# Convolutions and a truncated Fourier layer: shifted copies on DMA, the inverse transform in fp32 with its frequency axes exchanged, engine orders rewritten

## The edit

Five things change at once.

- `copy_ob` (both images) and `copy_ga` (second image) become DMAs in the queue of the sync engine; the loads of the mixing weights, now in 18 pieces, stand between them.
- The inverse transform is fp32: no halves, no scale, hence no `squares`, `gram_products`, `mixed_norm`, `mixed_scale`, `z_low`, `d_low`. `dsel` goes into the products as it is.
- In the mixing weights and in `u` the frequency axes are exchanged. The row step of the inverse transform now works on the other axis, and its result `z` is the moving operand of the column step, which holds the waves as weights.
- The first reciprocal root of the statistics is one GpSimd `pow` instead of seven VectorE instructions.
- The list of every engine is written out in a new order. The lists call halves of a convolution block, the second kernel build comes before the first, and two of the first low halves move from GpSimd to VectorE.

```diff
-            def copy_ob(k, s):
-                dve.wait_ge(ol_done, s * sum(OPARTS) + sum(OPARTS[:k + 1]))
-                a, b = groups(k)
-                c = max(a, 1)
-                nc.vector.tensor_copy(o_b[0:64, :, c - 1:b - 1, 1:W + 1], o_a[0:64, :, c:b, 1:W + 1])
-                nc.vector.tensor_copy(o_b[64:128, :, a:b, 1:W + 1], o_a[64:128, :, a:b, 1:W + 1]).then_inc(ob_done, 1)
+            def copy_ga(n):
+                sp.wait_ge(*GL[1][n])
+                a, b = GN[1][n]
+                sp.dma_start(g_a[0:64, :, a:b], g_b[0:64, :, a:b]).then_inc(ga_copied[n], 16)
+                sp.dma_start(g_a[64:128, :, a + 1:b + 1], g_b[64:128, :, a:b]).then_inc(ga_copied[n], 16)
+
+            def copy_ob(n, s):
+                first, last = OB[n]
+                sp.wait_ge(ol_done, s * sum(OPARTS) + sum(OPARTS[:last]))
+                a, b = groups(first)[0], groups(last - 1)[1]
+                c = max(a, 1)
+                sp.dma_start(o_b[0:64, :, c - 1:b - 1], o_a[0:64, :, c:b]).then_inc(ob_copied[s][n], 16)
+                sp.dma_start(o_b[64:128, :, a:b], o_a[64:128, :, a:b]).then_inc(ob_copied[s][n], 16)
...
+            load_x(0)
+            load_consts(0)
+            load_consts(1)
+            load_tables()
+            load_weights(1)
+            load_small()
+            load_weights(0)
+            load_x(1)
+            load_corners(0, 8)
...
-                terms = [(d_hl[:, 0], rows_t[:, 0]), (d_hl[:, 0], rows_t[:, 1]), (d16, rows_t[0:96, 2]), (d_hl[:, 1], rows_t[:, 0])]
+                terms = [(dsel, first_t), (last, last_t[0:QB])]
                 for n, (waves, rhs) in enumerate(terms):
...
-                                ins = nc.tensor.matmul(zr_ps[k % 3][at:at + LP, S * H * o:S * H * (o + 1)], waves[:, 4 * k + 2 * o + q], rhs[:, l],
+                                ins = nc.tensor.matmul(zr_ps[k % 3][at:at + LP, S * W * o:S * W * (o + 1)], waves[:, 4 * k + 2 * o + q], rhs[:, l],
...
-                for s in range(S):
-                    for o in range(2):
-                        for n, (a, b) in enumerate(PAIRS):
-                            for q in range(2):
-                                rows = slice(64 * q, 64 * q + 64)
-                                ins = nc.tensor.matmul(ps[q][:, SLOT[s], o], (z_hi, z_lo)[a][rows, 2 * k + o, H * s:H * s + P], cols_t[rows, b],
-                                                       start=(s == 0 and o == 0 and n == 0), stop=(s == S - 1 and o == 1 and n == len(PAIRS) - 1))
...
+                for q in range(2):
+                    rows = slice(64 * q, 64 * q + 64)
+                    nc.tensor.matmul(zc_ps[(2 * k + q) % 5][0:H, 0:4 * W], second_t[rows], z[rows, 2 * k:2 * k + 2].rearrange("p o n -> p (o n)"),
+                                     start=True, stop=True).then_inc(i2_ps, 1)
...
-            warm(2, bank[4])
+            warm(4, bank[4])
             logits(0)
             weight_sums()
-            warm(5, bank[4])
+            warm(3, bank[4])
+            warm(2, bank[4])
+            kernels(1, 0)
             kernels(0, 0)
-            warm(3, bank[4])
-            kernels(1, 0)
...
-            gram_products(61, n_gram)
-            mixing()
-            warm(7, zr_ps[0])
+            warm(7, zr_ps[2])
+            bank_products(0, 0)
...
+            bank_products(4, 1)
+            last_row_products()
             rows_back(0)
             rows_back(1)
...
```

More of the change, by code:

```diff
@@ L65 @@
 _at = 0
-for _name, _n in (("wave", 2 * NW), ("pick", 2 * 4 * P), ("rows", 3 * 2 * S * H), ("cols", 2 * W)):
+for _name, _n in (("wave", 2 * NW), ("pick", 2 * 4 * P)):
     F16_CONSTS[_name] = (_at, _at + _n)
@@ L69, with conv_fourier_kernel @@
 N16 = _at
+NBACK = 2 * 2 * S * W + H
 def groups(k):
     return CG * k, min(CG * k + CG, G)
-def conv_fourier_kernel(nc, x, corners, weights, small, consts, tables, x2_dram, out):
+def conv_fourier_kernel(nc, x, corners, weights, small, consts, tables, back, x2_dram, out):
     with ExitStack() as ctx:
@@ L197, in conv_fourier_kernel @@
         pick_t = table("pick").rearrange("p (h v m) -> p h v m", h=2, v=4)
-        rows_t = table("rows").rearrange("p (t l n) -> p t l n", t=3, l=2)
-        cols_t = table("cols").rearrange("p (t m) -> p t m", t=2)
+        first_t, last_t = (bck[:, 2 * S * W * n:2 * S * W * (n + 1)].rearrange("p (l n) -> p l n", l=2) for n in range(2))
+        second_t = bck[:, 4 * S * W:]
         eb = sml[:, 0:2 * EB].rearrange("p (v e) -> p v e", v=2)
@@ L294, in _, with load_consts @@
[L294 to L300, removed]
+            def load_consts(n):
+                at = (slice(0, N_EARLY), slice(N_EARLY, N32))[n]
+                sp.dma_start(cst[:, at], consts[:, at]).then_inc(const_ld[n], 16)
@@ new lines, in load_weights, with load_small, load_tables, load_corners @@
+            def load_weights(v):
+                sp.dma_start(wx[:, v, :, 1:1 + KH], weights[:, v]).then_inc(weights_ld[v], 16)
+            def load_small():
+                sp.dma_start(sml[:], small).then_inc(small_ld, 16)
+            def load_tables():
+                sp.dma_start(tab[:], tables).then_inc(tab_ld, 16)
+                sp.dma_start(bck[:], back).then_inc(back_ld, 16)
+            def load_corners(first, last):
+                for v, a, b in CORNERS[first:last]:
+                    sp.dma_start(corn[:, v, a:b], corners[v, :, a:b]).then_inc(corner_ld, 16)
@@ L317, in reload_x2 @@
                     sp.dma_start(res[s][:, cols], x2_dram[s].rearrange("n c m -> n (c m)")[:, cols]).then_inc(res_ld[s], 16)
+            load_x(0)
[7 more added lines that the diff above has]
+            load_corners(0, 8)
+            load_corners(8, 9)
+            copy_ob(0, 0)
+            copy_ob(1, 0)
+            load_corners(9, 10)
+            copy_ob(2, 0)
+            copy_ob(3, 0)
+            load_corners(10, 11)
+            copy_ga(0)
+            copy_ga(1)
+            load_corners(11, 13)
+            load_corners(13, 14)
+            copy_ob(0, 1)
+            copy_ob(1, 1)
+            copy_ob(2, 1)
+            copy_ob(3, 1)
             store_x2(0)
+            load_corners(14, 16)
             reload_x2(0)
+            load_corners(16, 17)
+            load_corners(17, 18)
             store_x2(1)
             reload_x2(1)
-            for a, b in OUT:
-                store_out(sp, a, b)
+            store_out(sp, 0, 2)
+            store_out(sp, 2, 4)
+            store_out(sp, 4, 5)
+            store_out(sp, 5, 6)
+            store_out(sp, 6, 7)
+            store_out(sp, 7, 8)
             sp.wait_ge(out_st, 16 * len(OUT))
@@ L392, in _ @@
                 nc.gpsimd.tensor_tensor(dst, out_copies[:, n].rearrange("n (s m) -> n s m", s=S), dst, ALU.add).then_inc(out_pool, 1)
+            root()
+            g_low(0, 2)
+            g_low(0, 3)
+            o_low(0, 0)
+            o_low(1, 0)
+            o_low(2, 0)
+            o_low(3, 0)
+            o_low(4, 0)
+            g_low(1, 1)
+            o_low(0, 1)
+            o_low(1, 1)
+            o_low(2, 1)
+            o_low(3, 1)
+            clear_last()
+            o_low(4, 1)
+            add_residual(0)
+            add_residual(1)
+            add_residual(2)
+            add_residual(3)
+            normalise2(3)
+            normalise2(4)
+            normalise2(5)
+            clear_d()
+            final_add(0)
+            final_add(1)
+            final_add(2)
+            final_add(3)
         @block.scalar
@@ L452, in normalise2 @@
                 if s == 0:
-                    for low in GL[1][1:]:
+                    for low in GL[1]:
                         act.wait_ge(*low)
@@ L483, in _ @@
             U_PARTS = ((0, 0, 0), (3, 0, 3), (5, 1, 1), (6, 1, 2))
[L485 to L492, removed]
-                nc.scalar.activation(u_room[:, room:room + b - a], corn_flat[:, a:b], ACT.Square, accum_out=square_sums[:, n:n + 1]).then_inc(squares_done, 1)
             def u_out(s, parts):
-                act.wait_ge(squares_done, len(SQUARES) - 1)
                 act.wait_ge(u_ps, 2 * s + 1)
@@ L546, in _ @@
             normalise(0, 1)
-            gate_exps(0)
             g_high(0, 1)
+            g_high(0, 2)
             normalise(0, 2)
-            g_high(0, 2)
+            g_high(0, 3)
+            residual(0, 0)
             normalise(0, 3)
-            g_high(0, 3)
-            for k in range(NCH):
-                relu(k, 0)
+            relu(0, 0)
+            relu(1, 0)
+            relu(2, 0)
+            relu(3, 0)
+            residual(0, 1)
+            relu(4, 0)
             normalise(1, 0)
@@ L559, in _ @@
             g_high(1, 1)
-            residual(0)
-            residual(1)
-            for k in range(3):
-                relu(k, 1)
-            squares(0)
+            residual(1, 0)
+            residual(1, 1)
+            relu(0, 1)
+            relu(1, 1)
+            relu(2, 1)
             relu(3, 1)
-            squares(1)
+            normalise2(0, (0, 8))
```

(288 more changed lines are left out.)

405 lines of the change are left out of this document (156 added, 249 removed).

## What the kernel has to compute

```python
gate = softmax(pooled @ gate_w.T + gate_b)
kw1 = einsum('be,eoihw->boihw', gate, experts_w1) + conv1_w      # kw2, kb1, kb2 likewise
out1 = relu(per_sample_conv3x3(x, kw1, kb1))
L0 = x + per_sample_conv3x3(out1, kw2, kb2)
...
X = einsum('bcnm,in,jm->bcij', x, Px_f, Pt_f)                    # 33 x 33 modes of 96 x 96
out_kept = einsum('bcij,coij->boij', X, R)
L1 = real(einsum('boij,in,jm->bonm', out_kept, Px_i, Pt_i))
...
x = x + L0(gn(x)); x = x + L1(gn(x))
```

## The kernel as it stood

| | |
|---|---|
| median of 3 runs | 130.94 us (130.61 to 131.87) |
| profiled execution, its own time | 130.95 us |
| its span on the slowest core | 128.9 us |
| mean granted TensorE clock on that core | 0.955 |
| busy: TensorE, VectorE, ScalarE, GpSimd | 98.2, 101.2, 76.6, 37.2 us |
| DMA | 20.63 MB, mean 160 GB/s |

### One profiled run, no edit

The page is one execution under the profiler, slowest core; times in us unless marked ns, Lnnn a source line. Parts: engine busy times, 40 slices in busy tenths (PEclk is TensorE's granted clock), DMA queues, the critical chain, the costliest instruction groups (busy, mean ns, idle before and its releaser), DMA issues.

```text
span 128.9 us, 4085 instructions; the slowest of 8 cores (124.7 to 128.9 us)
## 1 busy us (share of the span) xinstructions
PE 98.2 (76%) x1721; PEld 68.4 (53%) x1721; DVE 101.2 (79%) x250; ACT 76.6 (59%) x132; POOL 37.2 (29%) x48
## 2 busy tenths in 40 slices
PE   0005738999993999999768999999978990999620
PEld 0003504455653466555425569999967951888510
DVE  3356698689999999989999779996796699489560
ACT  4003991039655997299649899998951942326600
POOL 6000274004651070048683460750000000001730
PEclk9999999999999599999999999999999999689975
DMA  3999999999999800019400006993075000003785
GB/s 82 204 272 298 333 335 343 317 316 329 332 334 328 295 20 5 0 40 222 106 5 0 0 0 174 255 246 78 0 204 166 7 5 0 5 0 105 213 251 174
DMA packets 13617, 20.63 MB, mean 160 GB/s; under 512 B 7072, under 2 KB 11680, under 8 KB 12576
## 3 DMA queue, kind: packets, MB, share of 16 engines
q1 hardware_dynamic: 13600, 20.38, 53.2%
HBM read 15.66 MB, written 4.72 MB: 158 GB/s over the span
## 4 chain that ended last, share of the span: by engine, by line
PE 40%; DVE 36%; ACT 7%; DMA 6%; issue 5%; POOL 2%; SPq 1%; DVEq 0%; POOLq 0%; ACTq 0%
PE bank L1000 11%; PE bank L1053 6%; PE bank L1202 6%; DMA xin<-in_x 6%; PE bank L1083 4%; PE bank L1067 4%; DVE o_room L735 4%; PE bank L1224 3%; DVE o_room L736 3%; DVE bst L647 3%; DVE u L800 2%; DVE norm L842 2%; DVE bst L752 2%; ACT wx L509 2%; DVE wx L828 2%
## 5 line engine op out<-in xcount | busy, mean ns | idle before, releaser
L1000 PE MATMUL bank<-o_room,kern 128*64 128x480 f16 (+1 forms) x90 | 20.7, 383 | 0.4 <-DVE o_room L736 0.4
L1001 PE MATMUL bank<-o_room,kern 128*64 128x480 f16 (+1 forms) x90 | 20.8, 384 | 0.0
L345 POOL TENSOR_TENSOR o_room<-o_room 128x480 f16<-128x480 f32 (+3 forms) x16 | 12.6, 790 | 22.3 <-ACT o_room L441 21.6
L1000 PE MATMUL bank<-g_a,kern 128*64 128x480 f16 x90 | 18.9, 367 | 0.0
L1001 PE MATMUL bank<-g_b,kern 128*64 128x480 f16 (+1 forms) x90 | 18.2, 359 | 0.0
L439 ACT ACTIVATE o_room<-bank,kb,wsc 128x480 f32<-128x480 f32 (+2 forms) x12 | 7.9, 680 | 13.0 <-PE bank L1001 13.0
L1000 PEld LDWEIGHTS bank<-o_room,kern 128*64 128x64 f16 x90 | 9.8, 115 | 8.9 <-issue 3.6
L1000 PEld LDWEIGHTS bank<-g_a,kern 128*64 128x64 f16 x90 | 9.7, 109 | 7.1 <-issue 0.3
L392 POOL TENSOR_TENSOR o_room<-t_hl,o_room 96x384 f32<-96x384 f32 x4 | 3.9, 994 | 32.4 <-ACT t_hl L539 32.4
L340 POOL TENSOR_TENSOR g_b<-norm,g_b 128x576 f16<-128x576 f32 (+1 forms) x5 | 7.3, 1459 | 20.0 <-ACT g_b L409 20.0
L1001 PEld LDWEIGHTS bank<-g_b,kern 128*64 128x64 f16 x90 | 9.7, 109 | 0.3
(11 more groups left out here) (146 smaller groups left out, 253.5 us busy)
## 6 DMA issues: line engine op xcount, KB each, us to landing
corn<-in_corners SPq DMA_DIRECT2D x6, 1088.0 KB, 20.3
corn<-in_corners SPq DMA_DIRECT2D x2, 1360.0 KB, 31.8
xin<-in_x SPq DMA_DIRECT2D x6, 384.0 KB, 7.6
x_scratch<-xin SPq DMA_DIRECT2D x8, 288.0 KB, 4.9
o_room<-x_scratch SPq DMA_DIRECT2D x16, 144.0 KB, 3.0
out<-o_room SPq DMA_DIRECT2D x2, 576.0 KB, 4.3
out<-o_room SPq DMA_DIRECT2D x4, 288.0 KB, 3.8
tab<-in_tables SPq DMA_DIRECT2D x1, 609.0 KB, 16.7
```

The source lines that it names most:

```text
L345: nc.gpsimd.tensor_tensor(dst[p0:p1, 1, a:b, 1:W + 1], o32[p0:p1, k, g0:g0 + b - a], dst[p0:p1, 0, a:b, 1:W + 1], ALU.subtract).then_inc(o ...
L1000: nc.tensor.matmul(ps[0:64, 0:ng[0] * W], left[:, wp, d, :], lo[:, gp, a:a + ng[0], d:d + W], **edge)
L1001: ins = nc.tensor.matmul(ps[64:128, 0:ng[1] * W], right[:, wp, d, :], hi[:, gp, a:a + ng[1], d:d + W], **edge)
```

## Timing with the edit

Change in run time: +7.6%.

The kernel takes 140.56 us (139.98 to 141.25, 4 runs), against 130.9 before. The ratio is 1.076, 95% interval 1.066 to 1.086: slower by 9.7 us. The forecast was 125.0 us, and its range ended at 129.5. The ratio and the medians of the experiments leave out executions in which one die ran slower than the other; 140.56 us is the median of all four (the two undisturbed ones took 140.79 and 141.25). The profiled execution took 140.79 us; its span on the slowest core is 139.0 us, and the mean clock of that core 0.878 (before: 0.955).

What follows compares the result with a forecast made beforehand. TensorE was taken to set most of the order, with VectorE beside it almost without a gap. 130.9 - 1.5 - 4 - 3 + 5.4 - 0.9 - 1.5 = 125.4 us; predicted 125.0 us, range 120.5 to 129.5.

Steps and rivals of the forecast that it cites:

- the price of the inverse transform: Inverse transform: eight dearer fp32 steps cost 5.4 us more, less 0.9 us given back from the old slow start.
- strongest way to slower: Column products of a step don't overlap (another 5 us) and DMA copies arrive late (2 to 3 us): near 133 us.
- The fp32 steps themselves: Inverse transform: a new row step takes 1.37 us, two overlapping column products about 0.7, against 0.78 and 0.62 before.
- The gap ahead of the inverse transform: Before the inverse transform: scale and halves vanish, selection starts as soon as its bank is ready, 3 us gained.
- The start and the middle: First convolution without second kernel build ahead: 1.5 us; 38 to 47 us stretch and mixed-value scale, copies on DMA: 4 us.
- The smaller backlog at the end: End of the kernel: VectorE loses the low halves, so its backlog there shrinks by about 1.5 us.

## Review

### Why the prediction was wrong

**The main cause.** The kernel became slower by 9.7 us because TensorE ran most of the new fp32 inverse transform at 1.2 GHz. It stood idle for 2.2 us ahead of it, the granted clock fell to 0.50 at about 108.5 us and rose again only at about 125.5 us, though the engine was busy in all of that time. The kernel before had the idle stretch (3.1 us) and the fall too, but its clock was back after 3.4 us: what is new is how long the low clock lasts. Two runs show the two halves of this. With 11 warming products in the idle gap the clock never fell: 133.84 us instead of 140.56. With the gap left as it was, but the products of the last frequency row reading 128 partitions (120 against zeros) instead of 8, the clock fell on three cores of eight and rose again after about 3.4 us: 132.74 us. On those three cores the transform took 19.2 us, against 26.7 to 28.3 on the seven cores of the changed kernel where the clock fell. So without the gap the clock doesn't fall, and once it has fallen a stretch in which half of the products use 8 partitions keeps it down. The old fp16 steps, of 96 and 128 partitions in the row step, had come out of the same dip in 3.4 us.

**The ledger.** On the slowest cores of the two profiles the transform starts 2.5 us earlier than before; its fp32 steps cost 4.9 us more at the high clock (18.9 us on the one core that kept it, against 14.0), and the low clock adds 7.8 (26.7 against 18.9); the end behind the last product is 0.1 shorter. That makes 10.1 us, the difference of the spans (139.0 and 128.9). The runs give the same sizes: the fp32 transform put alone into the kernel before costs 5.0 us with the clock held (135.71 against 130.7), and with the last row's products on 128 partitions the changed kernel is 7.8 us faster (140.56 against 132.74, about 1 us of which is the shorter row step, 8 x 0.13). What is left between these two runs, 132.74 - 135.71 = -3.0 us, is the copies on DMA and the new orders, with that 1 us of the row step in it, so about -2 for themselves. It is a difference of two runs, not a run of its own, and can't be split between the copies and the orders.

**The step that failed first: the price of the inverse transform.** It was forecast to take 4.5 us more (5.4 for eight dearer steps, less 0.9; all terms together gave 125.4 us, and 125.0 was forecast), and it took 12.7 us more (26.7 against 14.0). It was priced at the high clock throughout, and the slow start of the old one (3.22 us for three row steps instead of 2.34) was booked as 0.9 us that would come back. That slow start was the warning. Between 110 and 114 us the old kernel had a granted clock of 0.54 to 0.60 after an idle gap of 3.1 us, and the new list takes the seven warming products away from that place and still leaves a gap there, of 2.2 us. The prediction counted a gap as time only, and never as a cause of what follows it. Its strongest way to slower (column products that don't overlap, late copies) named neither the clock nor the partitions; two overlapping column products took 0.82 us, and late copies showed one wait of 1.9 us.

**The fp32 steps themselves** were forecast at 1.37 and 0.70 us and took 1.57 and 0.82 at the high clock, 8 x 0.32 = 2.6 us more in all. The kernel builds from which 1.37 came have products of 128 partitions; with 128 partitions in all products the row step took 1.44. The Trainium skill, "TensorE: Matmul & The Clock Gate", section "Why this matters for your kernels", holds that a single product of 32 partitions takes the time of one of 128. No run here times such a product alone: a whole row step with 8 partitions in half of its products was slower by 0.13 us than one with 128 in all, and what counted far more was the clock.

**The gap ahead of the inverse transform** was forecast to shrink by 3 us and shrank by 2.5: from the last mixing product to the first row step 4.7 us before (1.6 of it warming products), 2.2 after. This step was right in its size.

**The start and the middle** were forecast to give 5.5 us. The first convolution starts 1.0 us earlier (24.9 instead of 25.9), the last product of the convolutions 1.9 us earlier (74.8 instead of 76.7), but the mixing starts at 94.3 instead of 94.5, so nearly all of it was gone by then. The clock is at 0.50 from about 37 to 43.5 us, after a 1.9 us wait for a shifted copy (the kernel before had 3.4 us of low clock in that stretch), and from about 78 to 84.5 us, where products of the mixing weights with themselves used to stand in the waits. That their removal brings the second dip is borne out by the fp32 transform put alone into the kernel before, which leaves them out: seven cores of eight had a low clock there, none in the kernel before. Filling these two gaps as well kept the clock at 1.00 there and gained nothing (134.26 against 133.84 us with the last gap alone filled), and a new dip opened at about 90 to 95 us. Why this stage gives back what the convolutions win is not settled. One lead is in the chain of waits of the changed kernel: from 66 to 75 us it runs over four residual additions of GpSimd of 1.2 us each, on which the second statistics wait, where the kernel before has one; no run changed them. With the gaps filled an idle stretch of 1.7 us stood in it, and the profile shows nothing that TensorE waited for.

**The smaller backlog at the end**, 1.5 us, didn't come. From the last product to the end of the span it is 5.7 us before and 5.6 after.

The Trainium skill, same page, section "What's actually happening", says of the clock that "the default state is throttled, and activity releases the throttle." The traces agree where the clock came back during work after an idle stretch, after 3.4 us in the kernel before. In the changed kernel it came back late: the page of its profile has TensorE at nine tenths in every slice in which the clock stands at 5, but for the last, which is behind its last product.

### What to carry to other kernels

Before fillers or warming products are removed or moved, look at the granted clock behind the place where they stood; an idle stretch costs its own length and what the low clock adds to everything that follows, here 7.8 us behind a gap of 2.2. What follows it counts more than its length: behind 3.1 us of idle time the kernel before was back at the high clock after 3.4 us. Where the work behind it cannot be changed, warming products up to its very start help (11 of them: 133.84 us instead of 140.56). Products that use few partitions are a poor thing to put behind such a gap: letting them read all partitions against zeros cost no time here and was worth 7.8 us. This is shown for one shape of products in one kernel. And price a new operation from a row with the same partitions, at both clocks.

### What the runs showed that was not expected

- The same program on eight cores, in one execution: after a gap of 1.9 us core 0 kept clock 1.00, after 2.2 us core 6 fell to 0.50. A difference of 0.3 us in a wait went with one of 8 us in the end. Over 16 cores of two kernels the split was clean at this place, 1.88 us without a fall and 2.03 to 2.28 us with one, but elsewhere a wait of 1.88 us was followed by a fall (at 37 us on core 6).
- A busy TensorE stayed at 0.50 for 17 us on the slowest core, and for about 20 us on five others. On the slowest core it rose only behind two column steps that stood next to each other (122.78 to 125.59 us, eight records of 64 partitions).
- Keeping the clock up in two further stretches of about 7 us each gained nothing (134.26 against 133.84 us).
